# Reordering two engines' programs in the fused middle stage of a four-layer graph network

## The chip, the cores and the metric

The kernel runs on one core of a Trainium2 chip. The metric is the device time of one execution in microseconds (us); of several executions the median is taken. The engines named below are TensorE (PE: matmuls and transposes; PEld is its loading of weights), ScalarE (ACT: activations and copies), VectorE (DVE), GpSimd (POOL) and SyncE (SP, which issues the DMAs). Each runs its own program in order; they wait for each other through semaphores.

## What is computed

Four layers of a graph network, each with a residual and a layer norm ahead of it. The change lies between the first and the second layer, where the first one's result is finished and the second one's values are made:

```
h = jnp.maximum(_layernorm(x, axis=-1), 0.0)
x = x + _L0_gnn_ref(h, adj, ...)          # ends with: hidden = hidden @ W_out + b_out; return elu(hidden)
h = jnp.maximum(_layernorm(x, axis=-1), 0.0)
x = x + _L1_gnn_ref(h, adj, ...)          # begins with: Wh = einsum('nf,hfd->hnd', x, W); e_src, e_dst from Wh
```

x has 2048 rows of 512 numbers in f32.

## The kernel before, in words

The rows of x are 16 tiles (NT) of 128 rows, in 4 chunks (NC) of 4 tiles (CH). `middle` is the fused stage: for each tile it does the output product of layer 0, the ELU, the residual, and then, six steps later (AHEAD = 6), the normalised tile's product for layer 1. Each engine's program is a loop over n from 0 to 21, unrolled; tile n is in the first half and tile t = n - 6 in the second half of the work. What each does for a tile:

- PE: `turn_o(n+1)` transposes layer 0's output (L927) into the one bank `psT`; `product(n)` multiplies it by W_out (L935); `turn_h(t+1)` transposes the normalised tile (L943) into the one bank `psH`; `value(t)` multiplies it by layer 1's weights (L954), in two halves s into the two banks `psV[s]`, 8 matmul records each; `score_row(t-1)` transposes the scores (L962).
- ACT: `values(t-1)` copies the two halves of `psV` out, for each half the values (L1025) and the scores (L1026), the second of which counts up `v_taken`; `turned_o(n+1)` copies `psT` (L998); `root(c)` takes the square root for a chunk's layer norm (L1007), at n = 4, 8, 12, 16; `turned_h(t+1)` copies `psH` (L1020); `expo(n)` is the exponential of the ELU (L1002); `normed(t+2)` applies layer norm and ReLU to a tile (L1013). Square root and exponential stand in different tables, so a switch between them brings an ACT_TABLE_LOAD.
- DVE: `exponent(n)` adds the bias (L1056) and takes the minimum with 0 for the exponential (L1058); `residual(n)` waits for the exponential, adds it, updates x and takes the statistics (L1063 to L1067); `norm(c)` does a chunk's layer norm at n = 4, 8, 12, 16, around ACT's `root(c)`, ending with L395; `token_sum`, `score_rows` and steps that quantise layer 2's weights fill in.
- POOL makes layer 0's scaled tiles and a biased copy of x; SP stores that copy and the score rows.

The waits that bear on the change: `turn_h(t)` waits for `normed(t)` and for `turned_h(t-1)`; `normed(t)` waits for its chunk's layer norm and, from tile 2 on, for `turn_h(t-2)`; `value(t)` waits for `turned_h(t)` and, half by half, for `values(t-1)` (through `v_taken`); `turn_o(t)` waits for `turned_o(t-1)`; `expo(n)` waits for DVE's minimum; `residual(n)` for `expo(n)`.

Chunk 0's layer norm is done in step n = 4, behind tile 3's residual. In that step ACT's order is turned_o(5), root(0), expo(4), normed(0), then step 5's turned_o(6), expo(5), normed(1). PE's is ... product(5), turn_h(0), turn_o(7), product(6), turn_h(1), value(0). Chunk 3's is done in step n = 16. There ACT's order is values(9), root(3), turned_h(11), normed(12); values(10), turned_h(12), normed(13); values(11), turned_h(13), normed(14). PE's is turn_h(11), value(10), score_row(9); turn_h(12), value(11), score_row(10); turn_h(13), value(12), score_row(11).

Of the kernel before, what the change touches and what calls it, by code (L numbers as in the profile page):

```python
# [27 lines left out]
NT = N // P  # L28
KT = D // P
CH = 4  # L30
# [67 lines left out]
def scope(nc, ctx):  # L98

    def sb(name, shape, dtype):  # L100
        return ctx.enter_context(nc.sbuf_tensor(name, shape, dtype))

    def pb(name, shape, dtype=F32):
        return ctx.enter_context(nc.psum_tensor(name, shape, dtype))

    def sem(name):
        SEMS.append(nc.alloc_semaphore(name))
        return SEMS[-1]

    return sb, pb, sem  # L110
# [730 lines left out]
def middle(nc, k):  # L841
# [2 lines left out]
    AHEAD = 6  # L844
    LAST = NT + AHEAD
    WEIGHT_STEPS = 9
    with ExitStack() as ctx:
        sb, pb, sem = scope(nc, ctx)
        w, bias = k.wout, k.bout
# [31 lines left out]
        @block.sync  # L881
        def _(sp):
            sp.dma_start(wt.rearrange("p (k n) -> p k n", k=KT), k.w2.rearrange("(k p) n -> p k n", p=P)).then_inc(w2_in, 16)
            sp.dma_start(b4[:], k.m_b4.unsqueeze(0).to_broadcast([P, D])).then_inc(b4_in, 16)
            for t in range(NT):
                sp.wait_ge(xb_made, t + 1)
                sp.dma_start(k.x1_dram[P * t:P * t + P, :], xb[t % 2][:]).then_inc(x_out[t % 2], 16)
            for c in range(NC):
                sp.wait_ge(a_taken, c + 1)
                sp.dma_start(k.a_dram[0:H, CW * c:CW * c + CW], k.arow[0:H, CW * c:CW * c + CW]).then_inc(k.a_out[1], 16)  # L890
                if c == NC - 2:
                    sp.wait_ge(k.a_out[1], 16 * (NC - 1))
                    sp.wait_ge(wsteps, WEIGHT_STEPS)
                    sp.dma_start(k.abc[0][:, 0:ROW], k.a_dram[0:1, 0:ROW].to_broadcast([P, ROW])).then_inc(k.a_in[0], 16)
            for s in range(2):
                sp.wait_ge(x_out[s], 16 * NT // 2)
# [22 lines left out]
        @block.tensor  # L919
        def _(pe):  # L920
            def turn_o(t):
                pe.wait_ge(o_made, t + 1)
                if t:
                    pe.wait_ge(oT_made, t)
                for f in range(KT):
                    src = k.V[:, t, f * P:(f + 1) * P] if t < DIVIDED else o[t % 2][:, f * P:(f + 1) * P]
                    last = pe.transpose(psT[:, f, :], src, k.ident[:])  # L927
                last.then_inc(o_turned, 1)

            def product(t):  # L930
                pe.wait_ge(oT_made, t + 1)
                if t >= 2:
                    pe.wait_ge(z_made, t - 1)
                for f in range(KT):
                    last = pe.matmul(psO[t % 2][:], oT[t % 2][:, f, :], w[:, f, :], start=(f == 0), stop=(f == KT - 1))  # L935
                last.then_inc(p_done, 1)

            def turn_h(t):
                pe.wait_ge(h_made, t + 1)
                if t:  # L940
                    pe.wait_ge(hT_made, t)
                for f in range(KT):
                    last = pe.transpose(psH[:, f, :], h[t % 2][:, f * P:(f + 1) * P], k.ident[:])  # L943
                last.then_inc(h_turned, 1)

            def value(t):
                pe.wait_ge(hT_made, t + 1)
                for s in range(2):
                    if t:
                        pe.wait_ge(v_taken, 2 * (t - 1) + s + 1)  # L950
                    else:
                        pe.wait_ge(k.folded, 2 * s + 2)
                    for f in range(KT):
                        last = pe.matmul(psV[s][:, 0:HD + H], hT[t % 3][:, f, :], k.w1[:, f, s, :], start=(f == 0), stop=(f == KT - 1))  # L954
                    last.then_inc(v_done, 1)

            def score_row(t):
                c, s = divmod(t, CH)
                pe.wait_ge(v_taken, 2 * t + 2)
                if s == 0 and c:  # L960
                    pe.wait_ge(a_taken, c)
                last = pe.transpose(psA[0:H, s, :], k.sc[1][:, t, 0:H], k.ident[:])  # L962
                if s == CH - 1:
                    last.then_inc(a_done, 1)

            def fill(n):
                for _ in range(n):
                    pe.matmul(psV[0][:, 0:P], k.ident[:], k.ident[:], start=True, stop=True)

            pe.wait_ge(k.wout_in, 32)  # L970
            fill(5)
            turn_o(0)
            fill(5)
            for n in range(LAST):
                t = n - AHEAD
                if n < NT:
                    if n + 1 < NT:
                        turn_o(n + 1)
                    product(n)
                if n in (8, 12):  # L980
                    j = (n - 8) // 4
                    pe.wait_ge(wsq if j else wsum, 1)
                    pe.matmul(psS[:, j:j + 1], k.ones[:], st[:, 2 * j:2 * j + 1], start=True, stop=True).then_inc(wtot, 1)
                if 0 <= t + 1 < NT:
                    turn_h(t + 1)
                if t >= 0:
                    value(t)
                if t >= 1:
                    score_row(t - 1)
            score_row(NT - 1)  # L990

        @block.scalar
        def _(act):
            def turned_o(t):
                act.wait_ge(o_turned, t + 1)
                if t >= 2:
                    act.wait_ge(p_done, t - 1)
                act.activation(oT[t % 2][:], psT[:], ACT.Copy).then_inc(oT_made, 1)  # L998

            def expo(t):  # L1000
                act.wait_ge(m_made, t + 1)
                act.activation(e[t % 2][:], e[t % 2][:], ACT.Exp).then_inc(e_made, 1)  # L1002

            def root(c):
                cs = slice(CH * c, CH * c + CH)
                act.wait_ge(ln, CHUNK_LN * c + 1)
                act.activation(k.sd[:, cs], k.rv[:, cs], ACT.Sqrt).then_inc(sd_made, 1)  # L1007

            def normed(t):
                act.wait_ge(ln, CHUNK_LN * (t // CH + 1))  # L1010
                if t >= 2:
                    act.wait_ge(h_turned, t - 1)
                act.activation(h[t % 2][:], k.X[:, t, :], ACT.Relu, bias=k.nmr[:, t:t + 1], scale=k.rstd[:, t:t + 1]).then_inc(h_made, 1)  # L1013

            def turned_h(t):
                act.wait_ge(h_turned, t + 1)
                if t >= 3:
                    act.wait_ge(v_done, 2 * (t - 2))
                    act.wait_ge(summed, t - 2)
                act.activation(hT[t % 3][:], psH[:], ACT.Copy).then_inc(hT_made, 1)  # L1020

            def values(t):
                for s in range(2):
                    act.wait_ge(v_done, 2 * t + s + 1)
                    act.activation(k.V[:, t, HD * s:HD * s + HD], psV[s][:, 0:HD], ACT.Copy)  # L1025
                    act.activation(k.sc[1][:, t, H * s:H * s + H], psV[s][:, HD:HD + H], ACT.Copy).then_inc(v_taken, 1)  # L1026

            turned_o(0)
            for n in range(LAST):
                t = n - AHEAD  # L1030
                if t >= 1:
                    values(t - 1)
                if n + 1 < NT:
                    turned_o(n + 1)
                if n % CH == 0 and 0 < n <= NT:
                    root(n // CH - 1)
                if 0 <= t + 1 < NT:
                    turned_h(t + 1)
                if n == 10:
                    act.wait_ge(wsteps, 2)  # L1040
                    act.activation(sq[:], wt, ACT.Square, accum_out=st[:, 2:3]).then_inc(wsq, 1)
                if n == 14:
                    act.wait_ge(wsteps, 3)
                    act.activation(st[:, 4:5], st[:, 3:4], ACT.Sqrt).then_inc(wroot, 1)
                if n < NT:
                    expo(n)
                if 0 <= t + 2 < NT:
                    normed(t + 2)
            values(NT - 1)

        @block.vector
# [669 lines left out]
def program(nc, args, out):  # L1721
# [19 lines left out]
    with ExitStack() as ctx:  # L1741
# [40 lines left out]
        with ExitStack() as rows:  # L1782
            k.arow = scope(nc, rows)[0]("arow1", [HM, N], F32)
            middle(nc, k)
# [40 lines left out]
```

## Time and profile before

| what | us |
|---|---|
| median of 3 runs | 1315.89 (1315.43 to 1318.73) |
| the profiled execution | 1316.69 |
| its span, first to last instruction | 1314.9 |
| PE busy in the span | 1251.5 |
| fused stage, about | 495 to 633 |

One execution was profiled. The rows below come from its page and its trace. In a row of the timeline stand the start in us, the duration in us, the engine, the line of the kernel, the operation, what it writes and reads, and how many instructions were merged (x4); behind it, in brackets, the time for which the engine had been idle and what ended that. The granted clock (PEclk) is the share of full speed at which TensorE was clocked.

### The profile page before, as it was taken

To read this page: it belongs to the slowest core of one execution; us is meant where nothing else is said; L and a number is where in the kernel's file an instruction comes from. 1 tells how busy PE (TensorE), PEld (TensorE's weight loads), DVE (VectorE), ACT (ScalarE), POOL (GpSimd) and SP (SyncE) were. 2 spreads that over 40 slices of the span, in tenths; PEclk is the share of its full clock that TensorE was granted. 3 is DMA by queue.
4 is the path that set the end of the run, shared out by engine and by line. 5 is a ranking of instruction groups with operands and counts; after the bars stand their busy time and mean duration, and the time that the engine had idled before them with its cause. 6 is when DMAs were issued, how large, how long until landed. Compare 5 with 4: busy or idle time off the path is not lost. (4 is left out here: it accounts for less than half of the span.)

```text
span 1314.9 us, 42663 instructions
## 1 busy us (share of the span) xinstructions
PE 1251.5 (95%) x19500; PEld 987.1 (75%) x19500; DVE 945.3 (72%) x1296; ACT 856.6 (65%) x901; POOL 88.2 (7%) x85
## 2 busy tenths in 40 slices
PE   5997999999999999999789999999999999999998
PEld 4886999999999994667689999999444444444443
DVE  7768999999999997655788888877765684332011
ACT  4776999999999963455799988885674352000000
POOL 0000000000000004320000000000000102331000
PEclk9997999999999999999989999999999999999999
DMA  9853111101111102101111101100700000000111
GB/s 349 310 187 127 46 55 35 66 35 67 35 61 41 35 3 80 39 35 42 43 35 36 36 36 36 36 4 23 276 1 1 1 1 0 0 0 8 40 40 40
DMA packets 25850, 76.99 MB, mean 59 GB/s; under 512 B 2960, under 2 KB 5904, under 8 KB 20816
## 3 DMA queue, kind: packets, MB, share of 16 engines
q1 hardware_dynamic: 25680, 74.40, 15.9%
q8 instruction: 147, 2.41, 0.8%
q14 instruction: 23, 0.19, 0.0%
HBM read 61.61 MB, written 12.78 MB: 57 GB/s over the span
## 5 line engine op out<-in xcount | busy, mean ns | idle before, releaser
L553 ACT ACTIVATE neg<-abc,bc 128x2048 int8<-128x2048 f32 x289 | 550.9, 1991 | 2.1 <-DMA abc<-a_dram 1.2
L821 PE MATMUL att_ps<-pair,AT 128*128 128x66 f16 x4096 | 371.9, 193 | 9.6 <-DVE pair L626 6.4
L821 PEld LDWEIGHTS att_ps<-pair,AT 128*128 128x128 fp8e4 x4096 | 369.6, 98 | 10.2 <-DVE pair L626 6.5
L823 PE MATMUL att_ps<-pair,neg 128*128 128x132 f16 x4096 | 372.0, 222 | 0.0
L823 PEld LDWEIGHTS att_ps<-pair,neg 128*128 128x128 fp8e4 x4096 | 370.7, 97 | 0.0
L817 PE MATMUL att_ps<-pair,pos 128*128 128x66 f16 x4096 | 264.5, 193 | 8.8 <-DVE pair L619 3.7
L817 PEld LDWEIGHTS att_ps<-pair,pos 128*128 128x128 fp8e3 (+1 forms) x4096 | 262.3, 97 | 10.5 <-DVE pair L619 4.5
L817 PE MATMUL att_ps<-pair,neg 128*128 128x66 f16 x4096 | 264.4, 194 | 2.3 <-issue 2.3
L817 PEld LDWEIGHTS att_ps<-pair,neg 128*128 128x128 fp8e3 (+1 forms) x4096 | 262.2, 99 | 2.2 <-issue 2.2
L662 DVE TENSOR_TENSOR neg<-neg,AT 128x2048 int32<-128x2048 int32 (+1 forms) x104 | 220.5, 2121 | 6.5 <-ACT neg L553 6.1
L652 DVE TENSOR_SCALAR neg<-abc,bc 128x2048 uint8<-128x2048 f32 x95 | 120.3, 1279 | 0.0
L1620 PE MATMUL late_ps<-V,col 128*128 128x512 f16 x448 | 96.9, 379 | 1.4 <-POOL col L1592 1.4
L671 DVE TENSOR_TENSOR raw<-att_ps,rc 128x396 f32<-128x396 f32 (+1 forms) x144 | 66.7, 516 | 42.9 <-PE att_ps L817 34.4
L1620 PE MATMUL late_ps<-Y,col 128*128 128x512 f16 x448 | 96.9, 379 | 0.0
L1620 PEld LDWEIGHTS late_ps<-V,col 128*128 128x128 fp8e3 x448 | 43.8, 98 | 54.5 <-issue 1.9
L1620 PEld LDWEIGHTS late_ps<-Y,col 128*128 128x128 fp8e4 x448 | 43.9, 98 | 52.8
L1710 DVE SCALAR_TENSOR_TENSOR X<-late_ps,l_fac,X 128x512 f32 x16 | 12.0, 751 | 96.9 <-PE late_ps L1620 86.2
L665 DVE TENSOR_TENSOR pos<-neg,AT 128x2048 int32<-128x2048 int32 (+1 forms) x36 | 74.0, 2055 | 1.2
L1670 ACT ACTIVATE Y<-l_z 128x512 f32 x16 | 10.1, 632 | 94.3 <-DVE l_z L1702 94.3
L321 PE MATMUL v_ps<-w,hT 128*128 128x272 f32 x256 | 63.6, 402 | 0.0
L954 PE MATMUL h_psV<-w,h1T 128*128 128x264 f32 x256 | 60.8, 392 | 0.0
L1144 PE MATMUL late_ps<-Q,AT 128*128 128x512 bf16 x256 | 58.0, 386 | 0.4 <-PEq L1152 0.4
(240 smaller groups left out, 1453.7 us busy)
## 6 DMA issues: line engine op xcount, KB each, us to landing
abc<-a_dram SPq DMA_DIRECT2D x22, 1024.0 KB, 4.7
abc<-in_adj SPq DMA_DIRECT2D x8, 1024.0 KB, 8.9
stage<-in_adj SPq DMA_DIRECT2D x8, 1024.0 KB, 8.6
X<-in_x SPq DMA_DIRECT2D x4, 1024.0 KB, 15.0
a_dram<-a SPq DMA_DIRECT2D x16, 256.0 KB, 8.5
x_dram<-x1b SPq DMA_DIRECT2D x16, 256.0 KB, 2.0
X<-x_dram SPq DMA_DIRECT2D x4, 1024.0 KB, 10.6
S<-a_dram SPq DMA_DIRECT2D x4, 1024.0 KB, 14.5
```

The source lines that it names most:

```text
L321: last = pe.matmul(psV[s][:, 0:HD + H], hT[t % 3][:, f, :], w[:, f, s, :], start=(f == 0), stop=(f == KT - 1))
L553: last = act.activation(neg[:, c, :].bitcast(I8), abc[h % 2][:], ACT.Sign, bias=k.bc[:, 0, c, h:h + 1])
L652: last = dve.tensor_scalar(neg[:, c, :], abc[h % 2][:], k.bc[:, 1, c, h:h + 1], EDGE, ALU.is_lt, ALU.mult)
L662: dve.tensor_tensor(nb[:, sl], nb[:, sl], at[:, sl], ALU.bitwise_and).then_inc(cut, 1)
L665: dve.tensor_tensor(pos[:].bitcast(I32)[:, sl], nb[:, sl], at[:, sl], ALU.bitwise_xor).then_inc(pos_made, 1)
L671: dve.tensor_tensor(raw[:, ts], ps[:, (BG * h + b) % 8, 0:n * CW_].rearrange("p (t s w) -> p t s w", t=n, s=SLOTS)[:, :, :, 0:W], k.rc[:, ...
L817: last = pe.matmul(ps[:, bank, o + s * WP:o + (s + 1) * WP], m[:, c, cols].bitcast(view), pair[b][:, c, s, l, :], start=first and s == 0 a ...
L821: pe.matmul(ps[:, bank, o:o + 2 * W], k.AT8[:, c, cols].bitcast(FP8), pair[b][:, c, 0].rearrange("p l w -> p (l w)"), start=first, stop=la ...
L823: last = pe.matmul(ps[:, bank, o:o + 4 * W], neg[:, c, cols].bitcast(FP8), pair[b][:, c, 1:3].rearrange("p s l w -> p (s l w)"), start=Fal ...
L954: last = pe.matmul(psV[s][:, 0:HD + H], hT[t % 3][:, f, :], k.w1[:, f, s, :], start=(f == 0), stop=(f == KT - 1))
L1144: return pe.matmul(k.ps[:, bank, :], k.AT8[:, c, t * P:(t + 1) * P].bitcast(FP8), k.Q[:, c, :], start=(c == 0), stop=(c == NT - 1), skip_g ...
L1620: last = pe.matmul(ps[:, bank, :], col[s % 2][:, c, :].bitcast(FP8E3 if r == 1 else FP8), moving(c, m), start=(c == 0 and m == 0), stop=(c ...
```

## The change

In the fused stage alone, on two engines.

- ACT, step n = 4: normed(0) stands ahead of expo(4) instead of behind it.
- ACT, step n = 16: normed(13) stands right behind normed(12), ahead of values(10), instead of at the end of step 17.
- ACT, step n = 17: values(11) stands right behind values(10), ahead of turned_h(12), instead of at the head of step 18.
- PE, step n = 17: value(11) stands ahead of turn_h(12) instead of behind it.

No instruction of the source is added or taken away, and no wait is changed; the semaphores are waited for at the same counts. The order becomes, for ACT: values(9), root(3), turned_h(11), normed(12), normed(13); values(10), values(11), turned_h(12); turned_h(13), normed(14). For PE: turn_h(11), value(10), score_row(9); value(11), turn_h(12), score_row(10); turn_h(13), value(12), score_row(11).

```diff
@@ -844,6 +844,7 @@
     WEIGHT_STEPS = 9
+    FINAL = NT - CH
@@ -981,9 +982,11 @@ (PE)
+                if t == FINAL - 1:
+                    value(t)
                 if 0 <= t + 1 < NT:
                     turn_h(t + 1)
-                if t >= 0:
+                if t >= 0 and t != FINAL - 1:
                     value(t)
                 if t >= 1:
                     score_row(t - 1)
@@ -1028,12 +1031,16 @@ (ACT)
-                if t >= 1:
+                if t >= 1 and t != FINAL:
                     values(t - 1)
+                if t == FINAL - 1:
+                    values(t)
                 if n + 1 < NT:
                     turned_o(n + 1)
                 if n % CH == 0 and 0 < n <= NT:
                     root(n // CH - 1)
+                if t + 2 == 0:
+                    normed(0)
                 if 0 <= t + 1 < NT:
                     turned_h(t + 1)
@@ -1044,8 +1051,10 @@
                 if n < NT:
                     expo(n)
-                if 0 <= t + 2 < NT:
+                if 0 < t + 2 < NT and t + 2 != FINAL + 1:
                     normed(t + 2)
+                if t + 2 == FINAL:
+                    normed(FINAL + 1)
             values(NT - 1)
```

## Rows read from the trace of the kernel before

**Rows 1.** The page, engines: busy us, share of the span, instructions.
```profile
PE 1251.5 (95%) x19500; PEld 987.1 (75%) x19500; DVE 945.3 (72%) x1296; ACT 856.6 (65%) x901; POOL 88.2 (7%) x85
```

**Rows 2.** Windows: stretch, length, busy us and count per engine, clock, DMA.
```profile
495.00:633.00 138.00, 131.34 (x538) 88.30 (x537) 85.17 (x164) 66.80 (x144) 35.27 (x28) 0.99 0.12 46
...
530.00:602.00 72.00, 72.00 (x299) 48.74 (x298) 43.34 (x85) 38.48 (x81) 18.59 (x15) 1.00 0.09 33
```

**Rows 3.** Waits of PE in the fused stage: us in total, times, longest.
```profile
PE h_psT L943 <- ACT h L1013: 4.8, 2, 2.6
```

**Rows 4.** Timeline around chunk 0's layer norm, all engines.
```profile
517.77 1.28 ACT L1002 ACT_TABLE_LOAD   x1
...
519.14 0.16 DVE L395 SCALAR_TENSOR_TENSOR nmr<-mv,rstd 128x4 f32<-128x4 f32 x1
...
520.06 0.43 DVE L1058 TENSOR_SCALAR e<-z 128x512 f32<-128x512 f32 x1
520.52 0.63 ACT L1002 ACTIVATE e<-e 128x512 f32<-128x512 f32 x1 [1.47 <-DVE e L1058]
521.05 0.80 ACT L1013 ACTIVATE h<-X,nmr,rstd 128x512 f32<-128x512 f32 x1
...
521.76 0.58 ACT L998 ACTIVATE o0T<-o_psT 128x512 f32<-128x512 f32 x1
...
521.91 0.66 PE L943 MATMUL h_psT<-ident,h 128*128 128x128 f32 x4 [2.56 <-ACT h L1013]
...
522.48 0.63 PE L927 MATMUL o_psT<-ident,o 128*128 128x128 f32 x4
...
524.95 0.80 ACT L1013 ACTIVATE h<-X,nmr,rstd 128x512 f32<-128x512 f32 x1
...
526.39 0.60 PE L943 MATMUL h_psT<-ident,h 128*128 128x128 f32 x4
```

**Rows 5.** Timeline of ACT around chunk 2's layer norm: copy, table load, exponential.
```profile
575.15 0.60 ACT L1020 ACTIVATE h1T<-h_psT 128x512 f32<-128x512 f32 x1 [1.93 <-PE h_psT L943]
575.76 1.28 ACT L1002 ACT_TABLE_LOAD   x1
577.06 0.63 ACT L1002 ACTIVATE e<-e 128x512 f32<-128x512 f32 x1
```

**Rows 6.** Timeline of PE around chunk 3's layer norm.
```profile
606.37 0.27 PE L962 MATMUL h_psA<-ident,rc 128*8 128x128 f32 x1
608.88 1.09 PE L943 MATMUL h_psT<-ident,h 128*128 128x128 f32 x4 [2.24 <-ACT h L1013]
609.76 5.01 PE L954 MATMUL h_psV<-w,h1T 128*128 128x264 f32 x16
614.61 0.27 PE L962 MATMUL h_psA<-ident,rc 128*8 128x128 f32 x1
614.72 0.60 PE L943 MATMUL h_psT<-ident,h 128*128 128x128 f32 x4
615.15 3.73 PE L954 MATMUL h_psV<-w,h1T 128*128 128x264 f32 x16
```

**Rows 7.** Timeline of ACT around chunk 3's layer norm.
```profile
608.01 0.82 ACT L1013 ACTIVATE h<-X,nmr,rstd 128x512 f32<-128x512 f32 x1 [0.82 <-DVE nmr L395]
608.73 0.36 ACT L1025 ACTIVATE V<-h_psV 128x256 f32<-128x256 f32 x1
608.99 0.17 ACT L1026 ACTIVATE rc<-h_psV 128x8 f32<-128x8 f32 x1
...
614.81 0.39 ACT L1025 ACTIVATE V<-h_psV 128x256 f32<-128x256 f32 x1 [1.33 <-PE h_psV L954]
...
615.36 0.60 ACT L1020 ACTIVATE h1T<-h_psT 128x512 f32<-128x512 f32 x1
```

**Rows 8.** Windows of PE alone: stretch, length, busy (count), granted clock, DMA.
```profile
609.00:610.00 1.00, 1.00 (x5) 0.50 0.00 0
...
612.00:613.00 1.00, 1.00 (x5) 0.82 0.00 0
```

## The prediction

> **What bounds the kernel now.** I read the page's engine shares first: TensorE (PE) is busy 95% of the span [rows 1]. A share of a whole span says little about one stage, so next came the windows by stage: the fused stage (495 to 633 us) has PE busy 131.3 of 138 us, and from 530 to 602 us PE has no gap at all, 72.00 of 72.00 [rows 2]. So whatever delays PE early in this stage is not made up later, and the stage can only become shorter where PE waits. The list of waits has one line that matters: the transposes `turn_h` wait for `normed` on ScalarE (ACT), twice, 4.8 us together [rows 3]. These are the two places that the change touches: 2.56 us before turn_h(0) [rows 4] and 2.24 us before turn_h(12) [rows 6]. In both, a chunk's layer norm ends on VectorE (DVE), ACT normalises the first tile, and PE turns it. The timelines there show each engine's order, which is fixed by the program; I follow the new order through them, counting the moved instructions and every wait that they meet. None of the moved steps issues a DMA; on the SP and POOL queues nothing changes place.
>
> **Part 1: normed(0) ahead of expo(4).** Before, the last layer norm instruction ends at 519.14 + 0.16 = 519.30 and normed(0) starts only at 521.05, behind expo(4), which waits for DVE's minimum (end 520.49) [rows 4]. Moved ahead it can start at 519.34 (the later normed(12) starts just as its layer norm ends [rows 7]) and end at 520.14, and turn_h(0) can run at 520.2 instead of 521.91. That is 1.7 us earlier, but it is not what PE gains, for two reasons.
>
> First, the table load. ACT's square root of the layer norm displaces the exponential's table, so a load of 1.28 us goes before expo(4). Today it runs at 517.77 [rows 4], hidden in the wait for the layer norm. Where an ordinary copy stands between the square root and the exponential, the load comes behind that copy: at 575.15 a copy, at 575.76 the load, at 577.06 the exponential [rows 5]. So with normed(0) between them the load runs from 520.15 to 521.43, and expo(4) starts at 521.44, not 520.52: 0.92 us later.
>
> Second, the next PE instruction. After turn_h(0) PE does turn_o(7), which waits for turned_o(6), and that stands on ACT behind expo(4). Before, it came 1.24 us after expo(4) began, with normed(0) between; now 0.53 us (the step from 520.52 to 521.05) after: 521.97 instead of 521.76, ending at 522.55 [rows 4]. turn_o(7) goes from 522.48 to about 522.65, 0.15 us later. Then DVE: residual(4) waits for expo(4), exponent(5) stands behind it, and expo(5) and normed(1) on ACT follow exponent(5), so normed(1) goes from 524.95 to 525.87 and ends at 526.67. turn_h(1), which ran at 526.39, waits until 526.72: 0.3 us later [rows 4]. PE has no gap after that [rows 2], so part 1 costs **+0.3 us**.
>
> Its bounds: if the load did not move behind normed(0), expo(4) would keep 520.52, turned_o(6) would come at 521.05, and PE would gain 0.7 us; if the whole delay of expo(4) reached PE, it would lose 0.92. I take +0.3, since the load's place behind a copy has a row of its own.
>
> The price of that load is also told by a page. In [rows 5] the exponential starts 0.02 us after the end of the load (575.76 + 1.28 = 577.04), and the load 0.01 us after the copy. The Trainium skill (ScalarE: Activation LUTs, What ACT_TABLE_LOAD costs) states about 1.28 us for the load and about 1.38 us more to drain, 2.66 us for each switch. The trace agrees on the first and shows nothing of the second here; by the page's price normed(1) would end near 528.05 and part 1 would be +1.7 us instead of +0.3.
>
> **Part 2: value(11) ahead of turn_h(12); values(11) ahead of turned_h(12); normed(13) behind normed(12).** The idea is plain: PE waits 2.24 us for normed(12), and value(11) has its transposed tile. But value(11) has a second wait: it overwrites the banks of value(10), so `v_taken` must say that ACT has copied those out. values(10) stands on ACT behind normed(12). It starts at 608.73, when normed(12) has begun at 608.01, and the first half is out at 608.99 + 0.17 = 609.16 [rows 7]. So value(11) can't fill the wait: what it needs is queued behind the thing that PE waited for. And normed(13) is now put between normed(12) and values(10): one more step of 0.72 us (608.01 to 608.73 [rows 7]), so the first half is out at 609.88 and value(11) starts near 609.95. It started at 609.76 [rows 6]: **+0.2 us**, though turn_h(12) no longer stands ahead of it. PE idles from 606.64 to 609.95, 3.3 us in place of 2.24.
>
> Then the clock. In the wait before turn_h(12) the granted clock falls from the 1.00 of the stretch before [rows 2] to 0.50 (1.2 instead of 2.4 GHz) and is back only in the slice 612 to 613 [rows 8]. The four transposes took 1.09 instead of 0.60 us, the sixteen matmul records of value(11) 5.01 instead of 3.73 [rows 6]: 1.8 us in all. I take the same loss after the new wait, now all within value(11). Start to start it took 614.61 - 609.76 = 4.85 [rows 6], 3.57 without the loss, so 5.3 us with all of it: it ends at 615.25.
>
> Only then comes turn_h(12), 0.43 us (614.72 to 615.15 [rows 6]), and this time is no longer spent in the wait. Worse, turn_h(13) comes right behind, and both use the one bank `psH`: it must wait until turned_h(12) has copied it. Before, a whole value(t) lay between two turns and hid that copy. On ACT values(11)'s second half goes first: a copy starts 0.20 us after PE's end (614.61 to 614.81) and the next ACT step 0.55 later (615.36), so turned_h(12) runs from 616.0 to 616.6 [rows 7]. turn_h(13) starts at 616.65 and value(12) at 617.1. Before, value(12) started at 615.15 [rows 6]: **+1.9 us**. From there the order is the old one and PE goes on without a gap, save that score_row(10) now lies in the wait.
>
> Its bounds: if the clock did not fall, 0.1 to 0.2 us; if values(10) were free so that value(11) started at 607.3, value(12) would start near 612.7, 2.4 us earlier than before; at the other end one more stretch at the low clock, +3.7.
>
> **The sum.** 0.3 + 1.9 = **+2.2 us**. The profiled execution took 1316.69 us (1.8 around the span of 1314.9), which would become 1318.9. It lies 0.80 above the median of the three runs, 1315.89, so I predict that median plus 2.2: **1318.1 us**. No later stage takes the delay up, since the next one starts from the last tile's scores.
>
> **The rivals.**
> It works as meant: the exponential's load stays hidden (0.7 us won) and value(11) runs in the wait (2.4 us won): 1312.8. For it speaks the wait itself; against it the rows that show values(10) behind normed(12) on ACT. 5%.
> The table load alone is misjudged: -0.7 + 1.9 = +1.2, 1317.1. 8%.
> The clock does not fall in the second wait: in the first one, 2.56 us long, no slow transposes followed (0.66 and 0.63 us [rows 4]), so such a wait does not always cost it. Part 2 is then 0.2 and the sum 0.5: 1316.4. 20%.
> Slower beyond what can be told from no change: the clock falls in the first wait too, which is now cut in two (about 0.9 us before turn_h(0), 2.0 before turn_o(7)), and product(6) runs at the low level. Its price is that of the second wait, 1.8 us, so 1319.9, and the same would follow if the low clock after the 3.3 us wait lasted twice as long. It decides from a loss of 1.75 us over the sum. For it speaks that PE's waits become more; against it that 2.56 us in one piece left the clock at 1.00. 13%.
> The forecast itself: 54%.
>
> **How the numbers follow.** About 0.3%, 3.9 us, is what a measurement can tell from no change. Forecast, table rival and clock rival lie within it (82%), the low-clock rival just beyond it (13%); as meant, the time lies at -3.1, mostly within it and at best slightly beyond, with part 1's full 1.7 (3% faster, 2% same). So faster 0.03, same 0.84, slower 0.13. The range leaves out the tail of the rival that works and of the one at the low clock, and adds some 1 us of spread, as the runs before show above their median: 1314.9 to 1320.5.
>
> **What would show it.** Right: in the after-trace turn_h(0) about 1.7 us earlier but turn_o(7) not; a table load behind normed(0); PE's second wait over 3 us long, ended by ACT's copy of value(10) and not by normed(12); a new gap of some 0.9 us between turn_h(12) and turn_h(13). Wrong: value(11) starting before normed(12) has ended, the load still before it, or a granted clock of 1.00 from 609 to 613.

## The result

| kernel | median us | executions | lowest to highest |
|---|---|---|---|
| before | 1317.50 | 20 | 1315.43 to 1321.34 |
| changed | 1321.56 | 20 | 1316.92 to 1323.81 |

The ratio of the two means is 1.0024, with a 95% interval of 1.0014 to 1.0033: the change costs 3.2 us, between 1.8 and 4.3 (the two medians lie 4.1 us apart). That is clear of zero; the estimate is less than the 0.3% named in the prediction, which the top of the interval passes. The median lies 1.1 us above the top of the predicted range.

The profiled execution of the changed kernel took 1323.19 us. Its engine shares, the same view as [rows 1]:

```profile
PE 1257.7 (95%) x19489; PEld 990.9 (75%) x19500; DVE 945.3 (72%) x1296; ACT 855.6 (65%) x901; POOL 88.0 (7%) x85
```

DVE does the same work in the same time; PE is busy 6.2 us longer with the same matmuls, so some of them ran slower. Next PE's waits in the fused stage, the same view as [rows 3]: who waited, for whom, us in total, times, longest.

```profile
PE h_psV L955 <- ACT rc L1029: 3.4, 1, 3.4
...
PE o_psT L928 <- ACT o0T L1001: 1.9, 1, 1.9
PE h_psT L944 <- ACT h L1016: 0.9, 1, 0.9
PE h_psT L944 <- ACT h1T L1023: 0.7, 1, 0.7
```

The two waits for `normed` (4.8 us together before) have become four, 6.9 us together. The one for normed(0) has shrunk from 2.56 to 0.9, but a new one of 1.9 follows, turn_o(7) for turned_o(6). The one for normed(12) is gone, and value(11) waits instead, for ACT's second copy (`rc`), 3.4 us. The fourth is turn_h(13) for turned_h(12).

The first wait in the timeline of PE, the counterpart of the PE rows of [rows 4], then of ACT:

```profile
521.53 0.66 PE L944 MATMUL h_psT<-ident,h 128*128 128x128 f32 x4 [0.85 <-ACT h L1016]
524.04 1.08 PE L928 MATMUL o_psT<-ident,o 128*128 128x128 f32 x4 [1.86 <-ACT o0T L1001]
524.92 4.63 PE L936 MATMUL o_psO<-wout,o0T 128*128 128x512 f32 x8
529.39 0.60 PE L944 MATMUL h_psT<-ident,h 128*128 128x128 f32 x4
```

```profile
520.66 0.81 ACT L1016 ACTIVATE h<-X,nmr,rstd 128x512 f32<-128x512 f32 x1 [1.59 <-DVE nmr L395]
521.49 1.28 ACT L1005 ACT_TABLE_LOAD   x1
522.78 0.63 ACT L1005 ACTIVATE e<-e 128x512 f32<-128x512 f32 x1
523.32 0.58 ACT L1001 ACTIVATE o0T<-o_psT 128x512 f32<-128x512 f32 x1
...
527.21 0.80 ACT L1016 ACTIVATE h<-X,nmr,rstd 128x512 f32<-128x512 f32 x1
```

The table load lies behind normed(0), expo(4) behind the load, turned_o(6) behind expo(4). (This execution reached chunk 0's layer norm 1.3 us later than the profiled one of before; the code up to there is the same, and the granted clock from 488 to 500 us was 0.86 in this one and 1.00 in the other.) turn_o(7) and product(6), at full clock 0.60 and 3.60 us, took 1.08 and 4.63. The second wait, the counterparts of [rows 6] and [rows 7], PE first:

```profile
609.37 0.27 PE L963 MATMUL h_psA<-ident,rc 128*8 128x128 f32 x1
613.00 6.84 PE L955 MATMUL h_psV<-w,h1T 128*128 128x264 f32 x16 [3.36 <-ACT rc L1029]
619.68 0.60 PE L944 MATMUL h_psT<-ident,h 128*128 128x128 f32 x4
620.11 0.27 PE L963 MATMUL h_psA<-ident,rc 128*8 128x128 f32 x1
621.05 0.63 PE L944 MATMUL h_psT<-ident,h 128*128 128x128 f32 x4 [0.67 <-ACT h1T L1023]
621.52 3.73 PE L955 MATMUL h_psV<-w,h1T 128*128 128x264 f32 x16
```

```profile
611.01 1.52 ACT L1016 ACTIVATE h<-X,nmr,rstd 128x512 f32<-128x512 f32 x2 [0.82 <-DVE nmr L395]
612.43 0.36 ACT L1028 ACTIVATE V<-h_psV 128x256 f32<-128x256 f32 x1
612.70 0.16 ACT L1029 ACTIVATE rc<-h_psV 128x8 f32<-128x8 f32 x1
```

value(11) starts 0.14 us after the first half of value(10) has been copied out at 612.86, behind both normalisations, and takes 6.84 us. The windows of PE (stretch, length, busy and count, granted clock, DMA), the same view as [rows 8]:

```profile
523.00:524.00 1.00, 0.00 (x0) 0.79 0.00 0
524.00:525.00 1.00, 0.96 (x5) 0.50 0.00 0
...
527.00:528.00 1.00, 1.00 (x3) 1.00 0.70 262
...
612.00:613.00 1.00, 0.00 (x0) 0.67 0.00 0
613.00:614.00 1.00, 1.00 (x2) 0.50 0.00 0
...
618.00:619.00 1.00, 1.00 (x4) 0.50 0.00 0
619.00:620.00 1.00, 1.00 (x7) 0.92 0.00 0
```

After both waits the clock is at 0.50, 1.2 GHz: into product(6), up to 527, and through nearly the whole of value(11), about twice as long as in the kernel before.

To compare executions whatever happened ahead of the stage, two stretches are read from each trace: **A**, from the end of chunk 0's last layer norm instruction on DVE (`nmr`) to the end of chunk 3's, which holds the first wait and ends before the second; **B**, from there to the end of the last score_row on PE. In the changed kernel `nmr` ends at 520.63 and 610.97 and the last score_row at 637.95: A = 90.34, B = 26.98. In the kernel before they end at 519.30, 607.97 and 631.58: A = 88.67, B = 23.61. The rows that these rest on, before and changed (chunk 0's of before is in [rows 4]):

```profile
607.81 0.16 DVE L395 SCALAR_TENSOR_TENSOR nmr<-mv,rstd 128x4 f32<-128x4 f32 x1
631.31 0.27 PE L962 MATMUL h_psA<-ident,rc 128*8 128x128 f32 x1 [0.43 <-ACT rc L1026]
```

```profile
520.46 0.17 DVE L395 SCALAR_TENSOR_TENSOR nmr<-mv,rstd 128x4 f32<-128x4 f32 x1
...
610.81 0.16 DVE L395 SCALAR_TENSOR_TENSOR nmr<-mv,rstd 128x4 f32<-128x4 f32 x1
...
637.68 0.27 PE L963 MATMUL h_psA<-ident,rc 128*8 128x128 f32 x1 [0.43 <-ACT rc L1029]
```

The difference is 1.67 + 3.37 = 5.04 us; the other 1.5 of the 6.5 us between the two spans lie before chunk 0's layer norm (1.3) and behind the stage (0.1). The median moved by less than this pair of profiles, so the pair alone can't tell the change from the luck of the clock.

The same caution holds for every time below. From the last score_row to the end all thirteen kernels that were profiled (these two and the runs below) have the same code, and yet that part took between 678.4 and 683.8 us. The four with matmuls put into PE's waits (below) took 678.4 to 681.5 there, the other nine 681.2 to 683.8, with one profile of each; why is open. So A and B say what happens in the stage, and a median holds some us of other things besides.

### The profile page after: what moved, and what is told of

It reads as the page before. It is cut to its first block and busy times, and to the rows that moved or that the text cites. A ratio compares the mean times of both kernels' runs of the same rounds, so it can differ in the third digit from the quotient of the medians.

```text
span 1321.4 us, 42652 instructions
## 1 busy us (share of the span) xinstructions
PE 1257.7 (95%) x19489; PEld 990.9 (75%) x19500; DVE 945.3 (72%) x1296; ACT 855.6 (65%) x901; POOL 88.0 (7%) x85
## 5 line engine op out<-in xcount | busy, mean ns | idle before, releaser
L936 PE MATMUL o_psO<-wout,o0T 128*128 128x512 f32 x128 | 58.6, 601 | 0.0
```

## The experiments

The theory at this point: the order costs what the steps of the prediction say (0.3 us in A, 1.9 in B), and what comes on top is the time at the low clock that PE's longer waits bring. The rivals: the loss is in the order alone; it is in one part only; the moved normed(13) makes it. All differences in us below are the ratio to the kernel before on the same chip, less one, times that kernel's median there (1317.89, 1317.70 and 1317.09), with the 95% interval.

**Each part alone.** The first part is these lines of ACT:

```diff
+                if t + 2 == 0:
+                    normed(0)
...
-                if 0 <= t + 2 < NT:
+                if 0 < t + 2 < NT:
                     normed(t + 2)
```

> The change's first part alone: normed(0) ahead of expo(4). Theory: turn_h(0) about 1.7 us earlier against the layer norm's end, but turn_o(7) about 0.2 us later, because the table load now runs behind normed(0) and turned_o(6) behind that. With the granted clock at 1.00 after the wait that is +0.3 us, with a stretch at 0.50 as in the profile of the changed kernel +1.7 us: time +0.3 to +1.7 us against before. Rival (PE's wait of 2.56 us shrinks and stays won): -1.0 to -1.7 us.

Measured: 1318.10, ratio 1.0003 (0.9991 to 1.0016), +0.4 us (-1.2 to +2.1). The rival's gain of a microsecond or more is left only at the edge of the interval. In the trace turn_h(0) runs 0.90 us after `nmr` (2.61 before), turn_o(7) 3.42 after it (3.18 before), and product(6) took 5.11 us at the low clock: A = 90.59, B = 23.62.

The second part alone is the rest of the diff.

> The change's second part alone: value(11) ahead of turn_h(12), values(11) ahead of turned_h(12), normed(13) behind normed(12). Theory: value(11) starts 0.2 us later against the layer norm's end, because the copies of value(10) stand behind both normalisations; value(12) starts 1.9 to 3.4 us later, by how long the clock stays at 0.50. Time +1.9 to +3.4 us. Rival (the part gains in itself and the first part costs): 0 to -2 us.

Measured: 1320.97, ratio 1.0024 (1.0014 to 1.0034), +3.2 us (+1.8 to +4.5): as much as the whole change. PE waits 3.36 us, value(11) takes 5.42. B = 25.55, not 26.98: the clock came back earlier than in the changed kernel's profile. And A = 90.35, though nothing is changed in A:

```profile
523.44 0.66 PE L944 MATMUL h_psT<-ident,h 128*128 128x128 f32 x4 [2.55 <-ACT h L1016]
524.01 0.81 PE L928 MATMUL o_psT<-ident,o 128*128 128x128 f32 x4
524.61 5.15 PE L936 MATMUL o_psO<-wout,o0T 128*128 128x512 f32 x8
```

These are PE's rows of the old order: the same wait of 2.55 us, after which the profiled execution of before kept its clock [rows 4]. Here the clock fell and product(6) took 5.15 instead of 3.60. The same code loses 1.7 us in one execution and nothing in another. Of the profiles of this old order, unfilled, the clock fell in one of three (A = 88.67, 88.65 and 90.35). Of those of the first part's order, with its wait of 0.85 us and the one of 1.86 behind it, it fell in all five (the changed kernel, this part alone and three runs below: A = 90.34 to 90.61, product(6) 4.63 to 5.30 us).

**Without the clock.** Matmuls on the identity, into banks that nobody reads at that time, fill PE's waits; in the changed kernel 7 ahead of turn_o(7), 13 ahead of value(11), 3 ahead of turn_h(0):

```diff
+                    if n == 6:
+                        fill(7)
...
                 if t == FINAL - 1:
+                    fill(13, psT[:, 0, :])
                     value(t)
+                if t == -1:
+                    fill(3)
```

> The changed kernel with matmuls on the identity, whose result nobody reads, in PE's waits: 3 ahead of turn_h(0), 7 ahead of turn_o(7), 13 ahead of value(11). Theory: what goes beyond the order (0.3 + 0.2 us) is the granted clock. With the waits filled it stays at 1.00, value(11) takes 3.7 us and not 6.8, product(6) 3.6 and not 4.6, and the time falls to +0.5 us against before. Rival (the loss lies in the order alone, or the fillers get in the way): the time stays at +3 us or more.

> The kernel before with the same fillers in its two waits: 10 ahead of turn_h(0), 9 ahead of turn_h(12). Theory: the clock stays at 1.00 in the stage, value(11) takes 3.7 us and not 5.0, turn_h(12) 0.6 and not 1.1: time -1.8 us, or less where the clock had not fallen in an execution. Rival (the clock costs nothing on the path): 0.

Measured: the changed kernel filled 1314.11, ratio 0.9974 (0.9964 to 0.9985), -3.4 us (-4.7 to -2.0); the kernel before filled 1313.71, ratio 0.9967 (0.9955 to 0.9980), -4.3 us (-5.9 to -2.6). Both are faster than I expected, and the stage does not account for it. Against the kernel before, the filled one's profile shows 1.7 us in B (21.93 against 23.61), as expected, nothing in A (88.67 in both), and 1.9 us behind the stage, where the code is the same. The filled changed kernel is 4.3 us shorter in A and B than the unfilled one and 5.1 us shorter behind them; against the kernel before, A and B together are not shorter but 0.7 us longer. (My +0.5 us for it counted 0.2 for the second part, the later start of value(11) alone, and left out the gap between turn_h(12) and turn_h(13), which the prediction's 1.9 holds.) So these medians by themselves don't show what the low clock costs; A and B do, for the stage. PE of the changed kernel, filled:

```profile
521.83 0.66 PE L944 MATMUL h_psT<-ident,h 128*128 128x128 f32 x4 [0.18 <-ACT h L1021]
522.32 1.73 PE L969 MATMUL h_psV<-ident 128*128 128x128 f32 x14
524.34 0.63 PE L928 MATMUL o_psT<-ident,o 128*128 128x128 f32 x4 [0.30 <-ACT o0T L1006]
524.81 3.60 PE L936 MATMUL o_psO<-wout,o0T 128*128 128x512 f32 x8
...
608.51 3.07 PE L969 MATMUL o_psT<-ident 128*128 128x128 f32 x26
612.03 3.80 PE L955 MATMUL h_psV<-w,h1T 128*128 128x264 f32 x16 [0.46 <-ACT rc L1034]
615.67 0.60 PE L944 MATMUL h_psT<-ident,h 128*128 128x128 f32 x4
...
617.04 0.63 PE L944 MATMUL h_psT<-ident,h 128*128 128x128 f32 x4 [0.67 <-ACT h1T L1028]
```

The matmuls are at full speed (3.60 and 3.80 us), and the order's cost stands alone: A = 89.08 against 88.67 in the filled kernel before, B = 23.94 against 21.93. That is **+0.4 and +2.0 us**. The medians of the two differ by less, 0.9 us by their ratios, with an interval of about 2 us on either side, so they neither contradict nor confirm the 2.4 us of the stage.

The second wait alone filled:

> The changed kernel with fillers in its second wait alone (13 matmuls on the identity ahead of value(11)). Theory: the change's loss is for the most part the low clock after the wait of 3.4 us; value(11) takes 3.8 us and not 5.4 to 6.8, the stage from chunk 3's layer norm to the last score row takes 23.9 us and not 25.5 to 27.0, and the time is 0 to +1.6 us against before. Rival (the filled kernel's gain came from the first wait): the time stays at +2.5 us or more.

Measured: 1318.20, ratio 1.0007 (0.9995 to 1.0018), +0.9 us (-0.7 to +2.4), B = 23.93. The rival's +2.5 us lies just outside the interval. In the stage the low clock after the second wait is gone: B is 3.0 us less than in the changed kernel's profile and 1.6 less than in that of the second part alone. But this profile is also 2.1 us shorter behind the stage than the changed kernel's, so the 2.3 us between this time and the change's 3.2 are not shown to be the clock alone. A = 90.61, the first wait at the low clock as in the changed kernel.

**The moved normed(13).** The second part, with normed(13) left where it was:

> The second part without moving normed(13): only value(11) ahead of turn_h(12) and values(11) ahead of turned_h(12). Theory: the copies of value(10) come 0.7 us earlier and PE's wait is 2.6 us and not 3.4, but normed(13) then stands behind turned_h(12) and holds turn_h(13) by the same 0.7 us, so by the order alone the cost stays +1.9 us, and what is won is some of the time at the low clock: +1.0 to +2.5 us against before. Rival (the moved normed(13) is what costs in part 2): -1 to +0.3 us.

Measured: 1320.32, ratio 1.0014 (1.0002 to 1.0026), +1.8 us (+0.3 to +3.4), B = 25.45 against 25.55 with the move. PE's wait is 2.66 us, but turn_h(13) waits 1.28 us for normed(13) instead of 0.67 for turned_h(12):

```profile
610.79 5.38 PE L955 MATMUL h_psV<-w,h1T 128*128 128x264 f32 x16 [2.66 <-ACT rc L1029]
616.01 0.60 PE L944 MATMUL h_psT<-ident,h 128*128 128x128 f32 x4
616.45 0.27 PE L963 MATMUL h_psA<-ident,rc 128*8 128x128 f32 x1
618.00 0.66 PE L944 MATMUL h_psT<-ident,h 128*128 128x128 f32 x4 [1.28 <-ACT h L1016]
```

So in B that move is neither the harm nor a help; the second part costs without it too.

**What holds value(11).** The changed kernel, with the copies of value(10) ahead of normed(12):

```diff
-                if t >= 1 and t != FINAL:
+                if t >= 1 and t not in (FINAL - 1, FINAL):
                     values(t - 1)
...
                 if n < NT:
                     expo(n)
+                if t == FINAL - 2:
+                    values(t)
                 if 0 < t + 2 < NT and t + 2 != FINAL + 1:
                     normed(t + 2)
```

> The changed kernel with values(10), the copies of value(10), ahead of normed(12). Theory: value(11) was held by those copies; now it starts about 0.4 us after turned_h(11) has ended, before the layer norm is done, PE's second wait is 1.0 us and not 3.4, the clock stays at 1.00 there, and value(12) starts some 2 us earlier than in the kernel before: -1.5 to -2.5 us against before, about 5 us less than the changed kernel. Rival (the copies are not what holds value(11), or turn_h(12) behind it costs as much as it wins): +2 us or more.

Measured: 1316.71, ratio 0.9995 (0.9985 to 1.0005), -0.7 us (-2.0 to +0.7). The time is won less fully than I expected, but the mechanism is there: value(11) waits 1.03 us and takes 3.80, and B is 21.61, 2.0 less than before and 5.4 less than in the changed kernel's profile. Most of the 2.0 is clock that did not fall: against the old order without a fall (21.93 in the filled kernel before) the new order wins 0.3 us. What is lost is in A, 90.59: the first part with its wait before turn_o(7) is still in this kernel.

Then value(11) is cut in two halves around turn_h(12) (`value(t, (0,))`, `turn_h(t + 1)`, `value(t, (1,))`, and ACT's values(11) likewise around turned_h(12)):

> As the run with values(10) ahead of normed(12), and value(11) cut in two halves with turn_h(12) between them (values(11) likewise around turned_h(12)). Theory: the gap of 0.7 to 0.9 us between turn_h(12) and turn_h(13) is the copy turned_h(12) with nothing of PE's to cover it; the second half now covers it and the gap goes: 0.7 us less than the run without the cut, -2.2 to -3.2 us against before. Rival (the gap is something else): no difference between the two.

Measured: 1316.15, ratio 0.9989 (0.9979 to 1.0000), -1.4 us (-2.8 to 0). PE no longer waits for turned_h(12), and B is 20.75, 0.86 less than without the cut. The medians differ by 0.6 us, within their intervals.

**The first part in another order.** In step 4 everything that PE waits for goes ahead of the table load:

```diff
-                if n + 1 < NT:
+                if n + 1 < NT and n != 5:
                     turned_o(n + 1)
...
                 if t + 2 == 0:
+                    turned_o(n + 2)
                     normed(0)
+                    normed(1)
...
-                if 0 < t + 2 < NT and t + 2 != FINAL + 1:
+                if 1 < t + 2 < NT and t + 2 != FINAL + 1:
                     normed(t + 2)
```

> As the run with the halves, and in step 4 ACT does turned_o(6), normed(0), normed(1) ahead of expo(4) and its table load. Theory: in part 1 turn_o(7) was held by turned_o(6) behind the table load and expo(4), and turn_h(1) by normed(1) behind expo(5); with all three ahead of the load turn_h(0), turn_o(7) and product(6) follow at once, PE waits 1.0 us and not 2.7 in two pieces, and the clock stays at 1.00: 1.6 us less by the order and up to 1.5 us by the clock, -4 to -6 us against before. Rival (expo(4), now 1.3 us later still, holds DVE and through it PE): no better than the run with the halves.

> The kernel before with the first part alone in its other form: ACT does turned_o(6), normed(0), normed(1) in step 4 ahead of expo(4) and its table load; the second part is not made. Theory: PE's first wait is 0.9 us and not 2.6, no wait follows before turn_o(7), and product(6) runs at 1.00: -1.6 us by the order and up to 1.5 more by the clock, -1.6 to -3.5 us against before. Rival (the gain of the combined kernel came from its second part): -0.5 us or less.

Measured: with the halves 1312.06, ratio 0.9955 (0.9940 to 0.9970), -5.9 us (-7.9 to -4.0); alone, on the kernel before, 1312.47, ratio 0.9966 (0.9954 to 0.9979), -4.5 us (-6.1 to -2.8), more than I gave it. Both are faster than both kernels. Not all of the 4.5 us is the order's: the profile of the run alone shows 1.8 us in A and 1.7 in B (21.94 against 23.61), where the code is that of before and the clock stayed after the same wait of 2.23 us. PE of the run with the halves:

```profile
521.47 0.66 PE L944 MATMUL h_psT<-ident,h 128*128 128x128 f32 x4 [0.85 <-ACT h L1018]
521.96 0.60 PE L928 MATMUL o_psT<-ident,o 128*128 128x128 f32 x4
522.39 3.60 PE L936 MATMUL o_psO<-wout,o0T 128*128 128x512 f32 x8
525.83 0.60 PE L944 MATMUL h_psT<-ident,h 128*128 128x128 f32 x4
...
607.11 2.02 PE L955 MATMUL h_psV<-w,h1T 128*128 128x264 f32 x8 [1.03 <-ACT rc L1031]
```

One wait of 0.85 us, then turn_o(7) at once: A = 86.85 here and 86.84 in the run alone, 1.8 less than the 88.67 of before, where the clock had stayed, and 3.5 less than the 90.35 of the same old order where it had fallen. expo(4), later still, did not hold PE.

The two waits that are left, filled:

> The kernel with both parts in their other form, with fillers in the two waits that are left (3 ahead of turn_h(0), 4 ahead of value(11), waits of 0.9 and 1.0 us). Theory: waits of 1 us left the clock at 1.00 in this stage, so nothing is left to win: as without the fillers, -5.5 to -6.5 us against before, less than 1 us apart. Rival (short waits cost clock time later too): 1 us or more below the kernel without fillers.

Measured: 1309.57, ratio 0.9940 (0.9925 to 0.9955), -7.9 us (-9.9 to -5.9). In the stage the fillers change nothing, A = 86.86 and B = 20.75 as without them. Yet the median is 2.5 us lower; the two ran on different chips and their intervals overlap. The two profiles are 4.1 us apart, 1.6 ahead of chunk 0's layer norm and 2.5 behind the stage. Whether the fillers win something behind the stage or this is chance is left open.

## Why the prediction was right or wrong

Of the 3.5 us between the forecast of 1318.1 and the median of 1321.56, 1.6 is the base and 1.9 the change, 4.1 by the medians where 2.2 was forecast; by the means it is 3.2, and the interval of 1.8 to 4.3 holds the 2.2. The mechanism held. What failed is two terms of the sum, the loss to the low clock and the base.

**Right: the order's steps.** The table load fell behind normed(0), and turn_h(0) came 1.7 us earlier against `nmr` while turn_o(7) came 0.2 later, as worked out. normed(1) started 6.58 us after `nmr` ended (527.21 - 520.63), where the working gave 525.87 - 519.30 = 6.57. value(11) started 2.03 us after chunk 3's `nmr` (613.00 - 610.97), where the working gave 609.95 - 607.97 = 1.98. The gap between turn_h(12) and turn_h(13) is there, 0.67 us. The filled pair measures the order alone at +0.4 in A and +2.0 in B, against +0.3 and +1.9. That also shows why the change doesn't do what it means to: each wait had a second one behind it, and the moved steps were put on the wrong side of it.

**Wrong: the clock's term.** The sum took the loss after the second wait as it was in the kernel before, 1.8 us, took none after the first, and put a fall there into a rival at 13%. In the profile of the changed kernel both went the other way at once: 90.34 - 89.08 = 1.3 us in A and 26.98 - 23.94 = 3.0 in B, 4.3 us at the low clock against 1.7 in the profile of before (23.61 - 21.93). The rival named both causes and their price, 1.8 us for each. For the first wait its chance was too small: the clock fell there in all five profiles of the new order. For the second it is open: the loss was 3.0 us in the changed kernel's profile and 1.6 in that of the second part alone (25.55 - 23.94), close to the 1.8 taken. What misled me was one row, the wait of 2.56 us after which the clock stayed: the run of the second part alone has the same wait with the other outcome. A single profile shows one draw of this. How much of the medians' difference is clock and how much order, no run separates.

**Wrong: the base.** The sum was laid on the median of three executions, 1315.89. Twenty gave 1317.50, 1.6 us more. On that base the forecast would have been 1319.7 and the range 1316.5 to 1322.1, which holds 1321.56. That three executions fell so low is luck. The range counted about 1 us of spread above the median; the executions of before reach from 1315.43 to 1321.34. One stretch at the low clock came to 1.7 us in this stage (B, 23.61 against 21.93), so the stage's two waits alone would not make that spread; what else does is open; the over 5 us by which unchanged code behind the stage varied between the profiles may be part of it.

**The load's price.** The load ended at 522.77 and the exponential began at 522.78, as in [rows 5]. The 1.38 us to drain, which the Trainium skill (ScalarE: Activation LUTs, What ACT_TABLE_LOAD costs) adds to each switch, do not show here; normed(1) ended at 528.01, 7.4 us after `nmr`, where that price would have made it 8.8. The measurement decides.

**The direction.** No change beyond 0.3% was the likeliest case, at 84%, and the estimate of 0.24% agrees, though its interval reaches 0.33%; the sign, slower by some microseconds, came out too.

## What to carry to other kernels

A step that is moved into a wait has to have all its own inputs there: list every wait of the moved instruction and look on which engine, and behind what, the releasing instruction stands; here the copy that frees the bank stood behind the very normalisation that PE waited for. Moving one wait's end forward wins nothing if the next instruction of the waiting engine hangs on the same queue; moving the whole group that it needs (the copy, both normalisations) ahead of the table load won 1.8 us in the stage with the clock at 1.00 in both, 3.5 where it had fallen, while moving one won nothing. Cost a wait of TensorE with its clock: take both outcomes into the sum, and try matmuls that nobody reads in the wait before reordering anything. Where two kernels differ by a few us, compare stretches of their traces too: here unchanged code behind the stage varied by over 5 us.

## What the runs showed of the hardware

The granted clock fell in some waits of 1.9 to 3.4 us and not in others of the same length in the same code (2.56 us: no fall; 2.55 us: product(6) at 5.15 instead of 3.60 us; 2.24 us in [rows 6]: a fall; 2.23 in the run of the first part in another order alone: none), and after the wait of 3.36 us value(11) took 5.42 us in one execution and 6.84 in another. In no profile of this stage did the slow matmuls follow the waits of 0.85 or 1.03 us alone. With the waits filled with matmuls the clock stayed at 1.00 through the stage from chunk 0's layer norm on. The kernel before was 0.33% faster so, of which its profile shows 1.7 us as clock in the stage. The Trainium skill (TensorE: Matmul & The Clock Gate, What's actually happening) says that the throttled state is the default and that activity releases it; that the clock stayed where fillers took the place of a wait fits this.
